# Key-buffer ones written by GpSimd and ScalarE instead of VectorE, at the start of a transformer block with experts

**Profiler page.** The page is one execution under the profiler, slowest core; times in us unless marked ns, Lnnn a source line. Parts: engine busy times, 40 slices in busy tenths (PEclk is TensorE's granted clock), DMA queues, the critical chain, the costliest instruction groups (busy, mean ns, idle before and its releaser), DMA issues.

```text
span 1817.2 us, 39113 instructions
## 1 busy us (share of the span) xinstructions
PE 1483.6 (82%) x15249; PEld 676.9 (37%) x15249; DVE 1278.4 (70%) x1974; ACT 1165.3 (64%) x2370; POOL 376.9 (21%) x415
## 2 busy tenths in 40 slices
PE   4669999999999788569999998999887898649970
PEld 2324444444443455212222222222221236538870
DVE  7787777777773465799999998999776752322244
ACT  4627777777677555239998987898765684213331
POOL 3400000000000455200000001001223211664273
PEclk9859899999899999769999999999987898869985
DMA  3513422121111344300100120111001304435763
GB/s 118 181 69 111 142 82 92 39 86 62 58 41 43 114 122 128 134 6 31 37 31 32 49 73 25 36 47 53 31 32 41 112 13 134 134 106 186 228 199 107
DMA packets 132776, 152.94 MB, mean 84 GB/s; under 512 B 13744, under 2 KB 107824, under 8 KB 132336
## 3 DMA queue, kind: packets, MB, share of 16 engines
q1 hardware_dynamic: 122480, 123.43, 21.8%
q0 software_dynamic: 10112, 27.01, 4.0%
HBM read 90.90 MB, written 63.46 MB: 85 GB/s over the span
## 4 chain that ended last, share of the span: by engine, by line
PE 46%; DVE 23%; issue 9%; ACT 9%; DMA 5%; SPq 4%; another core or an unknown queue 2%; POOL 1%; ACTq 0%; POOLq 0%; DVEq 0%
DVE row_max L624 17%; PE bank L593 16%; PE banks L569 10%; PE banks L537 6%; PE banks L1408 4%; ACT probs L678 4%; PE banks L1398 4%; DMA qk_parts<-parts 2%; SPq L487 2%; DMA q_work<-max_T 2%; PE banks L577 1%; ACT max_T L669 1%; ACT o_sums L689 1%; PE banks L324 1%
## 5 line engine op out<-in xcount | busy, mean ns | idle before, releaser
L624 DVE TENSOR_REDUCE row_max<-banks 128x2 f32<-128x1024 f32 (+3 forms) x896 | 940.5, 1104 | 168.4 <-PE banks L543 74.1
L678 ACT ACTIVATE probs<-banks 128x512 f32<-128x512 f32 (+3 forms) x1792 | 880.3, 551 | 214.2 <-PE banks L569 100.4
L593 PE MATMUL bank<-probs,v_ones 128*32 128x256 f32 (+3 forms) x7168 | 543.0, 381 | 20.0 <-ACT o_sums L689 16.6
L569 PE MATMUL banks<-q_work,k_work 51*128 51x512 bf16 (+3 forms) x1792 | 392.0, 376 | 62.9 <-ACT probs L678 28.5
L537 PE MATMUL banks<-k_work,q_work 48*128 48x512 bf16 (+3 forms) x1792 | 371.0, 384 | 74.2 <-DVE row_max L624 59.3
L569 PEld LDWEIGHTS banks<-q_work,k_work 51*128 51x128 bf16 x1792 | 103.2, 93 | 440.5 <-ACT probs L678 338.0
L716 POOL DMA_DIRECT2D heads_out<-o_sums x64 | 35.7, 557 | 1094.3 <-ACT o_sums L689 1094.3
L593 PEld LDWEIGHTS bank<-probs,v_ones 128*32 128x32 f32 x7168 | 147.9, 110 | 263.3 <-ACT probs L678 184.8
L1994 ACT ACTIVATE rope<-banks,expert 128x256 f32<-128x256 f32 x184 | 72.2, 475 | 185.1 <-PE banks L1398 92.1
L537 PEld LDWEIGHTS banks<-k_work,q_work 48*128 48x128 bf16 x1792 | 95.2, 96 | 139.3 <-DVE row_max L624 108.4
L1408 PE MATMUL banks<-expert,rope 128*128 128x128 f32 x736 | 100.4, 295 | 26.4 <-DVE k_work L1711 14.9
(11 more groups left out here) (206 smaller groups left out, 1161.3 us busy)
## 6 DMA issues: line engine op xcount, KB each, us to landing
expert<-expert_rows SPq DMA_DIRECT2D x46, 578.0 KB
qk_parts<-parts SPq DMA_DIRECT2D x64, 256.0 KB, 3.3
heads_out<-o_sums POOLq DMA_DIRECT2D x64, 256.0 KB, 4.2
q_work<-qk_parts SPq DMA_DIRECT2D x64, 128.0 KB
k_work<-qk_parts SPq DMA_DIRECT2D x64, 128.0 KB
sorted_in<-zeros SPq DMA_DIRECT2D x4, 1472.0 KB, 12.1
parts<-sorted_in SPq DMA_DIRECT2D x22, 256.0 KB
probs<-in_x SPq DMA_DIRECT2D x16, 256.0 KB, 3.6
```

What stands on the lines that cost most here:

```text
L569: last = pe.matmul(to[par][:, 0:G - c0], k[r:r + M1, pair, kt * P:(kt + 1) * P], q[r:r + M1, pair, qh * G + c0:(qh + 1) * G], start=True, ...
L593: last = pe.matmul(bank[7][32 * j:32 * j + 32, c0 + part * w:c0 + (part + 1) * w], v_ones[i % QB][:, kt, j, :], prob_slots[:, (e + j) % RI ...
L624: dve.tensor_reduce(row_max[:, qt, 2 * pair:2 * pair + 2, kh], self.buf_of("chunk", g, c)[:, :, 0:width], AX.X, ALU.max).then_inc(s["chunk ...
L678: act.activation(prob_slots[:, e % RING, 0:width], banks46[:, e % EXP_BANKS, 0:width], ACT.Exp, scale=SCALE).then_inc(s["exps"], 1)
```

**Timings so far.**

| what | before |
|---|---|
| TensorE / VectorE / ScalarE / GpSimd busy | 82% / 70% / 64% / 21% of the span |
| VectorE's two memsets of `k_work` | start at 2.07 and 8.59 us, 5.18 us each |
| statistics of the first group of x | start at 13.79 us |
| scale and offset of the first group (GpSimd) | start at 15.58 us |
| first normalisation (ScalarE) | starts at 17.56 us, after 15.5 us of waiting for GpSimd's offset |
| transpose, then weights (TensorE) | start at 19.35 and 21.39 us |
| first product with the rotary table (VectorE) | starts at 23.57 us, after 6.6 us of waiting for TensorE |
| load of the first keys (issue) | at 75.5 us |
| granted TensorE clock, 24 to 90, 90 to 130, 130 to 800 us | 0.93, 0.52, 0.91 of full speed |

**Computes.**

```python
x = x + attn_ref(_layernorm(x), ...)     # first layer
x = x + ffn_ref(_layernorm(x), ...)      # second layer

# first layer, cut
h = _layernorm(x, ln1_g, ln1_b)
q, k, v = split(h @ Wqkv)                # 16 heads of 8 features
q, k = rotate(q, cos, sin), rotate(k, cos, sin)
s = where(causal, q @ k.T / sqrt(8), -inf)
x = x + (softmax(s) @ v) @ Wo
x = x + gelu(_layernorm(x, ln2_g, ln2_b) @ W1 + b1) @ W2 + b2

# second layer, cut
x1 = _layernorm(x + (softmax(q @ k.T / sqrt(8)) @ v) @ Wo + bo, g1, be1)
p, i = top_k(softmax(x1 @ Wg + bg), 2)
out = _layernorm(x1 + sum(p * expert_i(x1)), g2, be2)
```

**Modification.** VectorE's two memsets are taken out. GpSimd writes the ones of partitions 96 to 127 in three memsets, one for each buffer, behind its other settings. ScalarE writes those of partitions 32 to 63 in three copies of a tile of ones. GpSimd waits for all six before it goes on; the sync engine's wait counts six in place of two.

```diff
                     if n == LOAD_FROM:
-                        sp.wait_ge(ones_set, 2)
+                        sp.wait_ge(ones_set, 2 * QB)
                     attend[1].load(sp, n - LOAD_FROM)
...
             pool.memset(minus_half[:, :], -0.5).then_inc(set_up, 1)
             pool.wait_ge(set_up, 1)
+            for i in range(QB):
+                pool.memset(k_work[HALF + 32:P, i, :], 1.0).then_inc(ones_set, 1)
+            pool.wait_ge(ones_set, 2 * QB)
...
-            for r in (0, HALF):
-                dve.memset(k_work[r + 32:r + HALF, :, :], 1.0).then_inc(ones_set, 1)
             first_moments(0)
             first_moments(1)
...
+            act.wait_ge(set_up, 1)
+            for i in range(QB):
+                act.activation(k_work[32:HALF, i, :].rearrange("p (a s) -> p a s", s=P),
+                               ones_b[32:HALF, :].rearrange("p (o s) -> p o s", o=1).broadcast_to([HALF - 32, 2 * S // P, P]),
+                               ACT.Copy).then_inc(ones_set, 1)
             first_z(0)
             ready(act)
             proj[1].input(act, 0)
```

**Predicted.** The prediction took the opening chain as the bound, with ScalarE's copies setting its new start. It took off the 7 us gained there and a little more, as the median of the runs before lay near their top: 1816 us, range 1807 to 1824 us.

**After the run.** The kernel needs nearly the same time, 0.46% less.

Over 20 runs each, the kernel took 1810.12 us at the median after the change (1803.64 to 1820.74) and 1819.51 us before (1807.7 to 1829.38). The ratio is 0.9954 with a 95% interval of 0.9936 to 0.9972, which is 8.4 us less (5.1 to 11.6, as shares of 1819.51 us); the two medians themselves lie 9.4 us apart. The median of 20 runs before lies 5 us under that of the first three. The profiled execution took 1807.93 us, with a span of 1805.8 us against 1817.2 us.

What follows compares the result with a forecast made beforehand.

Steps and rivals of the forecast that it cites:

- x and the statistics: Opening chain: x there at about 4 us, statistics taking 1.8 us and ending near 6 us, so no longer binding.
- ScalarE's three copies: Opening: estimated 6.2 us, ending at about 8.3 us; GpSimd's scale begins at about 8.4 instead of 15.58 us, 7.2 us earlier.
- the memsets as 10.4 us: VectorE's memsets at the start: of their 10.4 us, some 7 are gained.
- the rotary tables: Opening: there at 13.6 us, before the first product needing them at about 16.4 us, so the gain is not taken back.
- the way to a slower kernel: Attention: shifted start meets granted clock less well, gives back 12 us, ending at about 1829 us; slower by over 1%: 0.03.
- some 7 us for the mechanism: Opening chain: the earlier scale moves the whole kernel forward and the gain stays to the end, 0.4% of the time.
- those three runs might lie high: Whole kernel: three runs before lie 11 us apart, median near their top, so a little more than the 7 us off.

**Why the prediction was right.**

The main cause of the measured 8.4 us: two VectorE memsets of ones, not needed until much later, stood ahead of the first statistics on the chain that opens the kernel (statistics, scale, normalisation, products), and the time that was taken off that chain came off the end. With the change the first normalisation began 7.97 us earlier, at 9.59 instead of 17.56 us, and the first `max_T` of the attention (ScalarE's copy of the row maxima) 8.79 us earlier. Where the same two memsets were done twice instead, the normalisation came 13.02 us later and the kernel took 1832.67 us instead of 1820.2 us.

- The prediction said that x and the statistics would no longer bind, with the statistics ending near 6 us. They did not bind: the statistics began at 3.81 us and ended at 6.6 us, and GpSimd began the scale at 7.61 us, behind ScalarE's copies.
- It said that ScalarE's three copies set the new start, and sized them at 6.2 us by doubling a 1024-element row of 1.05 us for each (three such come to 6.3 us). The mechanism was right: GpSimd's last idle time was ended by those copies. The size was too large: a copy of twice the elements took 1.84 us, less than twice that row, and the three took 5.51 us, so the scale came 7.97 us earlier instead of 7.2 us.
- It counted the memsets as 10.4 us by their rows. They held VectorE for 13.0 us: with four in a row each began 6.51 us after the one before. That did not enter its sum, which went by start times, but it is what a write left on VectorE costs. With the two memsets kept on VectorE and only moved behind the statistics, the normalisation began at 7.34 us, the rotary products still had to wait for the second memset until 19.93 us, and the kernel took 1815.23 us against 1820.2 us, a ratio of 0.9966 (0.9947 to 0.9985). At the first `max_T` the order alone brought 5.6 of the 8.8 us; that the rest took the other engines, and not only a later place on VectorE, is not shown.
- It said that the rotary tables, landing at 13.6 us, would not take the gain back. They landed at 14.1 us, 1.5 us ahead of their first use. They are the next bound: with the ones off the start altogether, the first rotary product waited for them until 14.30 us.
- What it named as the way to a slower kernel, a granted clock that suits the shifted stages less and takes 12 us back, did not come: the stretch at half clock (0.50 granted) ahead of the first `max_T` lasted 25.36 us before and after and moved along with the rest.
- It gave 1816 us, 8.6 us under the 1824.59 us from which it started: some 7 us for the mechanism and the rest because those three runs might lie high. Both terms were too small. The change brought 8.4 us (5.1 to 11.6, which holds the 7), and the three runs lay 5 us above the 1819.51 us of 20 runs, so the time came out at 1810.12 us. That its whole 8.6 us are close to the 8.4 us that the change brought is luck, since it made them up of two things.

What the runs do not show is a one-for-one rule down to a microsecond. Taking the writes off the start altogether brought the normalisation forward by another 2.0 us, and yet the first `max_T` came at 109.81 us, later than the 108.00 us with the change; the projection took 3.8 us longer there. Of these, 1.6 us were lost in its first half, with the moved writes on GpSimd and the granted clock the same, and 2.2 us in its second half, with no such writes and a lower clock (0.87 against 0.90); what caused either part was not tested.

**What to carry to other kernels.**

At the start of a kernel look for the engine that waits longest for its first input, and go up its chain: work that nobody needs yet, as here ones that are first waited for at 75 us, cost its full length in this kernel when it stood ahead of the first statistics and much less behind them. Take the cost of such a write from the distance between starts, not from the length of its row. When an opening has been cut, see which load or wait ends last there next (here ScalarE's copies, then the rotary tables, which landed only 1.5 us ahead of their first use) before cutting further, and judge gains of a few microseconds on a kernel that spreads by 20 us by an early event in the trace together with many runs.

**What the runs showed of the hardware that was not expected.**

A VectorE memset of 32 x 6144 bf16 has a row of 5.18 us, but four of them in a row began at 2.07, 8.58, 15.10 and 21.61 us, 6.51 us apart, with 1.33 us shown as idle ahead of each but the first: 1.06 ns per element in place of the 0.84 ns of the row. It is not a fixed price of a memset: the small one of 128 x 64 f32 at 91.43 us in the kernel before has no idle time ahead of it. How it grows in between is not shown. The same 1.33 us stands ahead of a memset that follows other work, from 13.38 us, the end of the statistics, to 14.72 us. The Trainium skill, "VectorE: DVE Perf Modes", section "Zero memsets can be issued as uint32 (trn2)", says that a memset takes one cycle per element whatever the type; at the 0.96 GHz of VectorE's clock in the same page's section "Specifications" that is an estimated 1.04 ns. The 1.06 ns between starts is close to this, the row's 0.84 ns is not.

VectorE's `tensor_scalar` on 128 x 4 elements took 0.17 us in the kernel before:

```profile
15.12 0.17 DVE L1465 TENSOR_SCALAR first_var<-mv 128x4 f32<-128x4 f32 x1
```

After the change it took 1.49 us, ending at 6.62 us, where GpSimd's memsets of the ones end at 6.58 us; the statistics just before it, with the same memsets running, kept their 0.87 us. With GpSimd's memsets moved to 14.96 us it was the `tensor_scalar` at 20.69 us that took 1.66 us, ending at 22.35 us, where those memsets end at 22.32 us. The Trainium skill, "SBUF — State Buffer", section "Who interferes with whom", says that such a VectorE instruction can run in a mode that takes a port pair shared with GpSimd, and that whichever of the two comes second waits for the other's whole instruction. Both traces agree with that. The wait cost nothing after the change, since GpSimd waited for ScalarE's copies, which end at 7.53 us, anyway.
